# Inverting the first pair's softmax sums two slots earlier in ScalarE's program

**Trace summary.** One profiled execution on the slowest core, in us unless ns is written; L12 is line 12 of the kernel. 1 busy time (PEld: TensorE's weight loads), 2 busy tenths in 40 slices (PEclk: granted clock), 3 DMA queues, 4 the chain that ended last, 5 costly groups with the idle time before them and its releaser, 6 DMA issues.

```text
span 1091.9 us, 21835 instructions
## 1 busy us (share of the span) xinstructions
PE 1000.8 (92%) x6436; PEld 847.8 (78%) x6436; DVE 729.8 (67%) x2174; ACT 592.4 (54%) x1226; POOL 690.5 (63%) x785
## 2 busy tenths in 40 slices
PE   4799999999999998748999999999999999999990
PEld 3577777788877887527888788889888888989890
DVE  4578888888788886825678464655657674855634
ACT  1155556565565656515756465555556566655641
POOL 5456666666666664236477667676777767676543
PEclk8799999999999999958999999999999999999995
DMA  6333443443343424216556565666686666666646
GB/s 187 82 99 95 103 107 100 103 102 102 102 103 103 107 69 119 97 38 232 154 116 175 113 177 120 170 138 156 149 223 168 128 178 118 172 138 157 161 80 178
DMA packets 114992, 142.44 MB, mean 130 GB/s; under 512 B 15184, under 2 KB 88144, under 8 KB 114768
## 3 DMA queue, kind: packets, MB, share of 16 engines
q1 hardware_dynamic: 87600, 106.62, 33.1%
q0 software_dynamic: 24576, 33.57, 18.0%
q10 hardware_dynamic: 2720, 1.17, 0.4%
HBM read 90.71 MB, written 29.36 MB: 110 GB/s over the span
## 4 chain that ended last, share of the span: by engine, by line
PE 50%; DMA 2%; DVE 2%; ACT 1%; POOL 1%; issue 1%; SPq 0%; DVEq 0%; POOLq 0%; ACTq 0%
PE gate_bank L1272 16%; PE y_bank L1272 16%; PE value_bank L1272 16%; PE turn_bank L1282 2%; DMA acc_rows<-y,slots_now 1%; DMA last<-acc_rows 1%; DVE stats L1448 0%; DMA rw<-in_rw 0%; PE y_bank L1325 0%; DVE w_lo L1423 0%; DVE last L1459 0%; POOL acc_rows L1232 0%; POOL rw_placed L1251 0%; ACT w_hi L1349 0%; ACT gate L1362 0%
## 5 line engine op out<-in xcount | busy, mean ns | idle before, releaser
L1232 POOL DMA_INDIRECT acc_rows<-y,slots_now x128 | 202.7, 1583 | 127.2 <-ACT y L1376 98.6
L1441 DVE TENSOR_TENSOR hidden<-gate,value_bank 128x512 f32<-128x512 f32 x128 | 88.0, 688 | 192.4 <-ACT gate L1362 187.9
L916 DVE CUSTOM_DVE_ANT_0 scored<-score,band 128x178 f32<-128x178 f32 x512 | 149.9, 337 | 63.9 <-PE score L577 56.8
L765 ACT ACTIVATE probsT<-scoreT 128x356 f32<-128x356 f32 x256 | 117.8, 468 | 129.4 <-PE scoreT L606 97.7
L1362 ACT ACTIVATE gate<-gate_bank 128x512 f32<-128x512 f32 x128 | 76.7, 599 | 155.3 <-PE value_bank L1272 155.2
L1272 PE MATMUL y_bank<-w_hi,h_hi 128*128 128x256 f32 x512 | 146.8, 287 | 2.7 <-DVE weight_of L153 2.7
L1272 PE MATMUL y_bank<-w_lo,h_hi 128*128 128x256 f32 x512 | 142.4, 278 | 0.0
L1272 PE MATMUL y_bank<-w_hi,h_lo 128*128 128x256 f32 x512 | 142.3, 278 | 0.0
L1423 DVE TENSOR_TENSOR w_lo<-arena,w_hi 128x1024 fp32r<-128x1024 f32 x96 | 117.6, 1226 | 26.1 <-ACT w_hi L1349 26.1
L577 PE MATMUL score<-k_stack,q_stack 96*128 96x178 f32 x512 | 122.3, 322 | 6.2 <-DVE nmax L916 5.9
L606 PE MATMUL scoreT<-q_stack,k_stack 97*128 97x356 f32 x256 | 115.8, 453 | 0.0
(11 more groups left out here) (177 smaller groups left out, 2416.2 us busy)
## 6 DMA issues: line engine op xcount, KB each, us to landing
arena<-in_w SPq DMA_DIRECT2D x96, 512.0 KB, 4.0
k_stack<-high_k SPq DMA_DIRECT2D x128, 64.0 KB, 2.3
q_stack<-high_q SPq DMA_DIRECT2D x128, 64.0 KB, 2.3
arena<-in_xT SPq DMA_DIRECT2D x16, 256.0 KB, 2.8
arena<-in_x SPq DMA_DIRECT2D x16, 256.0 KB, 3.0
arena<-in_cT SPq DMA_DIRECT2D x16, 256.0 KB, 3.6
k_stack<-low_k SPq DMA_DIRECT2D x64, 64.0 KB, 2.3
q_stack<-low_q SPq DMA_DIRECT2D x64, 64.0 KB, 2.3
```

The source lines that it names most:

```text
L765: nc.scalar.activation(probsT[g % 2][:, u % HG, :, :].rearrange("p a s -> p (a s)"), scoreT[u % 2][:, 0:2 * SPAN], ACT.Exp, scale=1.0 / DH ...
L916: op = nc.vector.tensor_tensor_reduce(scored[t % 2][:, q, :], score[t % 2][:, q * SPAN:(q + 1) * SPAN], band[:, q, :], -1.0, BIG, ALU.add, ...
L1232: nc.gpsimd.indirect_dma_start(dram["acc"][c], bass.IndirectOffsetOnAxis(ap=now[:, m:m + 1], axis=0), y[m][:], None, compute_op=ALU.add).t ...
L1441: nc.vector.tensor_tensor(hidden[f % 2][:], gate[f % 2][:], value_bank[f % 2][:], ALU.mult).then_inc(hidden_ready, 1)
```

**Old kernel.**

- time, median of 3 (lowest to highest): 1091.85 us (1090.42 to 1093.73)
- profiled execution: time, span: 1093.73 us, 1091.9 us
- mean granted clock of TensorE: 0.963
- PE busy: 1000.8 us, 92%
- VectorE (DVE) busy: 729.8 us, 67%
- GpSimd (POOL) busy: 690.5 us, 63%
- ScalarE (ACT) busy: 592.4 us, 54%

**Reference program.**

```python
q, k, v = proj(query, Wq, bq), proj(key, Wk, bk), proj(value, Wv, bv)
q = q * cos + _rotate_half(q) * sin
k = k * cos + _rotate_half(k) * sin
scores = jnp.einsum('bhqd,bhkd->bhqk', q, k) / np.sqrt(D_K)      # 16 heads of 16
scores = jnp.where(dist <= WINDOW, scores, -1000000000.0)         # WINDOW = 50
p = jax.nn.softmax(scores, axis=-1)
out = jnp.einsum('bhqk,bhkd->bhqd', p, v)
out = out.transpose(0, 2, 1, 3).reshape(B, S, D_MODEL)
return out @ Wo.T + bo
...
x = _layernorm(x + _L0_attn_ref(...))
x = _layernorm(x + _L0_xattn_ref(x, ctx_1024, ctx_1024, ...))
x = _layernorm(x + _L0_ffn_ref(...))
```

**Modification.** On ScalarE the two activations that invert the sums of pair -2 are called in slot 4 of a pass in place of slot 6. In slot 4 they stand behind that slot's exponential of the scores and ahead of the bias of the queries. Pair -1 stays in slot 12: (t - 20) // 8 is -2 for t = 4 and -1 for t = 12. The other engines' programs stay as they are.

```diff
                     if t in (7, 15):
                         keep_values(it, t)
-                    if t in (6, 12):
-                        invert_sums(it, -2 if t == 6 else -1)
+                    if t in (4, 12):
+                        invert_sums(it, (t - 20) // 8)
                     if t == 4 and there(it, "Q"):
                         biased(it, 1)
```

**Predicted.** The prediction took TensorE to set the pace in the mixing stage. With 0 us saved and 0 us added in some 14 passes, it forecast 1091.8 us, unchanged, range 1089 to 1095.

**Outcome.** The kernel now needs 0.78% more time.

The changed kernel took 1098.68 us (median; 1098.38 to 1099.68) against 1091.78 us before, run beside it: ratio 1.0078, 95% interval 1.0054 to 1.0101. It is 6.9 us slower, where no change was forecast. These are four executions of each kernel; in all, 22 executions of the changed kernel were timed, at 1097.38 to 1105.55 us with a median of 1100.01.

A forecast was written before the change was run, and what follows sets the result against it.

The forecast's parts named there:

- TensorE sets the pace, and neither the sums nor their inverse are in its waits: Mixing stage: TensorE bounds it; its largest wait for another engine, 8.5 us in ten, is for layer-normalised rows, not softmax sums.
- The pair costs 0.85 us and its input costs no new wait: ScalarE slot 4: logarithm and exponential cost about 0.42 us each, some 0.85 us; sums are ready at 252.60, before 253.37.
- The late bias is absorbed: Query bias, up to 0.85 us later, ends near 255.05; GpSimd starts on it only at 255.34; VectorE's rotation may slip 0.1-0.2 us.
- Nothing is gained: GpSimd takes the inverse at 287.44 in the following pass, 3 us after it is ready, behind two subtractions; 0 us saved.
- The strongest way to end slower: Displaced query bias holds up rotation, stacks, then scores: 14 passes at 0.85 us, 12 us, 1104 us; chance of slower 0.10.

**Why the prediction was wrong.**

**The main cause.** The mixing stage runs in passes, one for each sequence, and a pass has 16 slots, one for each head. The change puts two activations, 0.76 us from the start of the first to the start of what follows them, ahead of the query bias in ScalarE's program. The query bias is what reads the bank of PSUM in which TensorE had projected the queries, and TensorE's next projection into that bank, the one for U, comes one slot later. Before, that projection started 0.15 us after the bias had ended, with no idle time shown: there was no slack. The changed kernel shows it: there TensorE stands idle 0.64 to 0.65 us for the bias in 12 passes in a row, and a steady pass (from one query bias to the next) takes 26.83 us instead of 26.08. TensorE sets the pace of this stage (it was busy over 96% of the time from 100 to 400 us before the change), so the loss came through. Its waits for the bias grew by 8.4 us over the whole trace, the time up to the start of the experts by 8.2 us, and the medians by 6.9 us, from 1091.78 to 1098.68. With the bias called first and the pair behind it, in the same slot, the wait vanished and the ratio to the kernel before was 0.9996. With the projection for U one slot later, so that the late bias no longer meets it, the mean pass was 26.40 us with the pair ahead of the bias and 26.38 us without. The medians of these two kernels were 1100.29 and 1097.11 us, and what makes that gap of 3 us stays open.

**"TensorE sets the pace, and neither the sums nor their inverse are in its waits": right, but it is the wrong list to ask.** The waits listed for the kernel before show what binds now. A dependency that is met just in time has no row there. The wait for the query bias was absent from 150 to 430 us and, after 0.75 us of delay, was the second largest of TensorE. In the first three passes of the kernel before it did show, with 1.02, 0.49 and 0.76 us; these rows name the dependency.

**"The pair costs 0.85 us and its input costs no new wait": right, a little large.** The bias started 0.76 us behind the start of the logarithm (283.06 to 283.82), since the records of one engine overlap (the second ends at 283.92); the sums were there 0.77 us before it (281.84 + 0.45 to 283.06).

**"The late bias is absorbed": this step failed.** The prediction followed two readers of the biased queries, GpSimd and VectorE, and there it was right: counted from the exponential of slot 4, GpSimd starts on them no later (2.34 us in both traces), VectorE 0.18 us later, and the rotation ends at the same time (5.58 and 5.59 us). It also followed the bank that the exponential of slot 5 reads, which had 1.1 us of slack; that exponential came 0.3 us later (2.66 to 2.95 us in the passes shown) and not 0.85. It never asked which matmul takes the bank that the bias itself reads, and so put the delay of TensorE at nothing: it was 0.75 us a pass. With the rotation of the queries held back as far as in the changed kernel, but the bank free in time, the kernel took 1091.46 us against 1091.75 before, so the part that was traced was free as claimed, and the part left out is where the loss arose. The Trainium skill, in "PSUM — Partial Sum Buffer", section "PSUM bank collisions raise a hardware error", says that the hardware does not arbitrate or stall when two engines access the same bank and partitions at the same time; by that rule the order must be kept by a semaphore, as this kernel does. The trace shows that semaphore's wait, and no run here tried to do without it.

**"Nothing is gained": right.** The prediction said that an earlier inverse of the sums would find GpSimd busy. GpSimd reaches it only behind the two subtractions that make the lower parts of keys and queries; it started at 291.79 us, 7.9 us after its input was there (283.50 + 0.42).

**The strongest way to end slower**, that the late bias holds up the rotation, the stacks and the scores for 12 us, was right in direction and near in size per pass (0.85 us forecast, 0.75 found), but that nearness is luck: it named the rotation and the stacks as the carrier. The rotation held back alone cost nothing; the bank carries the loss. With only the logarithm ahead of the bias, the bias was 0.31 us late, a pass 0.30 us longer and the ratio 1.0028, so the loss goes with the time by which the bias is late.

**What to carry to other kernels.**

An activation that drains a PSUM bank has two kinds of successors: who reads its output, and who overwrites its input. Before anything is put ahead of it, find the next matmul into that bank and compare its start with the end of the drain; if they lie as close as the 0.15 us here and that engine sets the pace, a delay is paid in full, as 0.77 us was with 0.75 us a pass here, although no wait is listed. Work with a distant consumer belongs behind the drain in the same slot, where it was free here.

**What the runs showed of the hardware.**

From the end of ScalarE's query bias to the start of the matmul that waits for it there were 0.14 us (284.64 to 284.78); 0.14 to 0.15 us in every steady pass of the changed kernel. The Trainium skill, in "Perfetto Trace Analysis", section "DVE / Act Engine Instruction (TENSOR_ADD, Activation, etc)", puts the end of an activation's record ahead of the propagation of its semaphore; the trace agrees in that there is such a gap, but does not show how much of it is the propagation. It is why a start 0.15 us behind the bias, before the change, had to be read as a dependency just met and not as slack: in all 12 steady passes of the kernel before, that matmul started 0.98 us after the bias had started, as steadily as in the changed kernel (0.96 to 0.97 us).
